# Decoder layer on eight cores: self-attention with the queries on the partitions, its relative term shifted through device memory

## The chip, the cores and the metric

The kernel runs on the eight NeuronCores of one Trainium2 chip. Each core computes one of the eight batch entries; nothing is exchanged between cores. The metric is the device time in microseconds (us) of the slowest core. The engines of a core are TensorE (PE in the profile, its weight loads PEld), VectorE (DVE), ScalarE (ACT), GpSimd (POOL) and SyncE (SP), which issues all DMAs here. Each engine works through its own list of instructions in order and waits on semaphores.

## The reference, cut to what matters

```python
# per core: x (256, 256), 16 heads of 16 features
# self-attention
Q, K, V = heads(LN(x) @ Wq + bq), heads(... Wk ...), heads(... Wv ...)
scores = Q @ K.T / sqrt(16)
rel_idx = clip(pos[None, :] - pos[:, None] + 128, 0, 256)
scores = scores + einsum('bhid,ijd->bhij', Q, rel_table[rel_idx])   # relative term
x = x + (softmax(scores) @ V) @ Wo + bo
# cross-attention to ctx (120, 256), softmax with 1 added to the denominator
x = x + xattn(LN(x), ctx)
# soft mixture of 8 experts with 128 slots each
xn, sn = rmsnorm(LN(x), norm_gamma), rmsnorm(slot_embeds, slot_norm_gamma)
logits = einsum('bnd,esd->bnes', xn, sn)
dispatch, combine = softmax(logits, over tokens), softmax(logits, over slots)
slots = einsum('bnd,bnes->besd', xn, dispatch)
x = x + combine @ (gelu(slots @ w1 + b1) @ w2 + b2)
```

Logits, dispatch and the experts' second product use operands split in a rounded high half and a low half (three products in place of one). All else is float32.

## The kernel before, in words

There is no scheduler: each engine's program is written out by hand, and the order in the file is the order on the engine. X has the 256 tokens as two tiles `t` of 128 partitions. `C` = 2 counts halves of the 256 features. There are four stages.

**Front.** Load x, normalise, transpose (`xt`), project.

**Self-attention.** 16 steps `g` (`PAIRS`). A step takes two blocks of 8 query positions; the partitions of a block are 16 heads x 8 positions, so its score matrix is 128 x 256. The queries stand as block-diagonal arrangements: `q_by_pos` (masked, transposed on PE, split in halves) for the relative term, `q_by_head` for the keys. Per block, `scores(g)` adds in one PSUM region three products of `q_by_pos` with a window of `rel` that is already shifted by position (L110 to L112) and two with `kt` (L1074). Then: `maximum` on DVE (L751), `exponentials` on ACT (L514), `inverse` on DVE (L758), `normalise` on POOL (L369), `transpose_prob` on PE (L1098), `copy_prob` on DVE (L769), and at the end of a token tile `contexts` (L1125), `projection` (L1143), `residual` (L775) and `statistics` of the next layer norm. Score banks alternate between 0 and 1. Between the steps the queues also do the slot embeddings: squares on ACT (L579), `scale_slots` on DVE (L825), transposes and splitting.

**Cross-attention.** Steps 16 to 23: four heads of one token tile each, 120 keys per head, the same chain of engines. Steps 16 to 19 need token tile 0, 20 to 23 tile 1, whose self-attention output must first be projected, added (`residual(0,1)`), normalised, transposed (`normed_t(1)`) and projected to queries (`queries2(1)`).

**Routing and experts.** `routed` makes the tokens' `xn3`, `routed_t` transposes them, `col_logits`, `fill_slots`, `row_logits`; then eight experts, `hidden` (L1342) and `outputs` (L110 to L112). Just ahead of `col_maximum(0)` DVE rounds and splits expert 0's second weight (L934, L956).

SP issues all input loads at the start (x, packs, slot embeddings, two experts), then waits until the self-attention's contexts are done, then loads `b2` and three more experts.

The diff touches nearly the whole of `decoder_layer` from the memory plan to the routing stage, so its functions are named here rather than printed.

## Time and profile before

| | |
|---|---|
| median of 3 runs | 183.11 us (183.1 to 203.33) |
| the profiled execution's own time | 183.03 us |
| span of its slowest core | 181.2 us |
| busy: PE / PEld / DVE / ACT / POOL | 168.4 / 138.9 / 108.0 / 105.4 / 84.5 us |
| instructions | 3724 |
| DMA | 23.14 MB, mean 128 GB/s |

The span is from the first to the last instruction of the slowest core; 1.8 us of the execution's time lie around it. A busy PE means that matmuls are in flight. The busy shares are means over four stages of different kinds, so the prediction reads each stage by itself.

### The profile page before, as it was taken

How to read it: one execution, taken by the hardware profiler on the slowest of the kernel's cores; microseconds unless marked ns; L12 is line 12 of the kernel's file. 1: busy time of each engine (PE TensorE's matmuls, PEld its weight loads, DVE VectorE, ACT ScalarE, POOL GpSimd, SP SyncE). 2: the span in 40 equal slices, each digit the busy share in tenths (PEclk: the TensorE clock that was granted, in tenths of full speed). 3: DMA queues.
4: the chain of work that ended last, by engine and by line, in shares of the span. 5: the costliest groups of instructions: out<-in, count | busy, mean ns of one | idle time of the engine just before them, and what ended most of it. 6: DMA issues, size and time to landing. Idle time of an engine off the chain costs nothing.

```text
span 181.2 us, 3724 instructions; the slowest of 8 cores (178.9 to 181.2 us)
## 1 busy us (share of the span) xinstructions
PE 168.4 (93%) x1420; PEld 138.9 (77%) x1420; DVE 108.0 (60%) x229; ACT 105.4 (58%) x320; POOL 84.5 (47%) x78
## 2 busy tenths in 40 slices
PE   7598999999999999899789949999899999999993
PEld 7386676666576657564558949999899999999992
DVE  1697555656997874689855889713734434325153
ACT  2126547895443345678631179399896696777800
POOL 0466057365693644475713300370065754945910
PEclk9889999999999999999879999999999999999999
DMA  5899999200000000199999200000059999000001
GB/s 87 250 301 313 324 285 330 104 5 0 0 4 0 0 4 0 56 284 282 290 311 328 82 0 4 0 0 4 0 174 316 306 288 308 6 0 4 0 0 58
DMA packets 13825, 23.14 MB, mean 128 GB/s; under 512 B 752, under 2 KB 10736, under 8 KB 13680
## 3 DMA queue, kind: packets, MB, share of 16 engines
q1 hardware_dynamic: 13808, 22.91, 41.0%
q8 instruction: 11, 0.18, 0.4%
q14 instruction: 6, 0.05, 0.1%
HBM read 22.64 MB, written 0.26 MB: 126 GB/s over the span
## 4 chain that ended last, share of the span: by engine, by line
PE 70%; DVE 16%; ACT 5%; issue 2%; POOL 2%; DMA 2%; DVEq 1%
PE banks L1342 16%; PE banks L110 10%; PE banks L1074 8%; PE banks L111 8%; PE banks L112 8%; DVE slot_emb L825 4%; PE banks L1098 3%; ACT prob L514 3%; DVE q_masked L716 2%; PE banks L1007 2%; PE banks L1143 2%; DVE neg_max L751 2%; DMA x_res<-in_x 2%; DVE w_split_lo L956 1%; PE banks L1125 1%
## 5 line engine op out<-in xcount | busy, mean ns | idle before, releaser
L514 ACT ACTIVATE prob<-banks,neg_max 128x256 f32<-128x256 f32 (+1 forms) x64 | 26.0, 420 | 23.1 <-DVE neg_max L751 23.1
L369 POOL TENSOR_TENSOR prob<-prob,rsum 128x512 f32<-128x512 f32 (+2 forms) x24 | 24.8, 1035 | 26.4 <-DVE rsum L758 23.6
L940 DVE TENSOR_TENSOR hid_lo<-banks,hid_hi 128x512 fp32r<-128x512 f32 x16 | 11.1, 692 | 30.3 <-ACT hid_hi L671 30.2
L461 POOL TENSOR_TENSOR w_split_lo<-late_w,w_split_hi 128x2048 fp32r<-128x2048 f32 x4 | 18.3, 4587 | 19.3 <-ACT w_split_hi L676 19.3
L751 DVE TENSOR_REDUCE neg_max<-banks 128x2 f32<-128x512 f32 (+1 forms) x24 | 16.2, 673 | 17.1 <-PE banks L1074 15.2
L461 POOL TENSOR_TENSOR w_split_lo<-early_w,w_split_hi 128x2048 fp32r<-128x2048 f32 x3 | 13.7, 4579 | 18.6 <-DVE w_split_hi L934 13.8
L1074 PE MATMUL banks<-kt,q_by_head 128*64 128x256 f32 x128 | 20.9, 405 | 0.0
L666 ACT ACTIVATE banks<-banks,lasting 128x128 f32<-128x128 f32 x64 | 17.8, 344 | 2.8 <-PE banks L1342 2.5
L110 PE MATMUL banks<-w_split_hi,hid_hi 128*128 128x256 f32 x64 | 18.7, 292 | 0.5 <-issue 0.5
L112 PE MATMUL banks<-w_split_lo,hid_hi 128*128 128x256 f32 x64 | 18.1, 283 | 0.0
L111 PE MATMUL banks<-w_split_hi,hid_lo 128*128 128x256 f32 x64 | 18.1, 283 | 0.0
L1342 PE MATMUL banks<-inp,early_w 128*128 128x128 f32 x128 | 14.9, 275 | 0.0
L1342 PE MATMUL banks<-inp,late_w 128*128 128x128 f32 x128 | 14.9, 275 | 0.0
L1342 PEld LDWEIGHTS banks<-inp,late_w 128*128 128x128 f32 x128 | 14.6, 192 | 0.0
L1342 PEld LDWEIGHTS banks<-inp,early_w 128*128 128x128 f32 x128 | 14.6, 192 | 0.0
L769 DVE COPY prob_t<-banks 128x512 f32<-128x512 f32 (+1 forms) x21 | 14.1, 673 | 0.4 <-PE banks L1098 0.4
L514 ACT ACTIVATION_READ_ACCUMULATOR prob<-banks,neg_max 128x1 f32 x64 | 13.3, 208 | 0.0
L110 PEld LDWEIGHTS banks<-w_split_hi,hid_hi 128*128 128x128 f32 x64 | 12.3, 192 | 0.6 <-issue 0.6
L110 PE MATMUL banks<-rel_hi,q_by_pos_hi 128*128 128x256 f32 x32 | 12.2, 382 | 0.1
L111 PEld LDWEIGHTS banks<-w_split_hi,hid_lo 128*128 128x128 f32 x64 | 12.3, 192 | 0.0
L112 PEld LDWEIGHTS banks<-w_split_lo,hid_hi 128*128 128x128 f32 x64 | 12.2, 191 | 0.0
L110 PEld LDWEIGHTS banks<-rel_hi,q_by_pos_hi 128*128 128x128 f32 x32 | 6.0, 188 | 6.6 <-issue 6.3
(161 smaller groups left out, 397.5 us busy)
## 6 DMA issues: line engine op xcount, KB each, us to landing
early_w<-in_w SPq DMA_DIRECT2D x8, 1024.0 KB, 12.2
late_w<-in_w SPq DMA_DIRECT2D x8, 1024.0 KB, 14.2
slot_emb<-in_slot_embeds SPq DMA_DIRECT2D x1, 1024.0 KB, 14.8
b<-in_b SPq DMA_DIRECT2D x1, 1024.0 KB, 7.1
...
```

Source lines behind the costliest of these rows:

```text
L110: nc.tensor.matmul(out, a.hi, b.hi, start=start, stop=False)
L111: nc.tensor.matmul(out, a.lo, b.hi, start=False, stop=False)
L112: return nc.tensor.matmul(out, a.hi, b.lo, start=False, stop=stop)
L369: nc.gpsimd.tensor_tensor(rows, rows, along(rsum[:, g % ROWS, own], "p (s a) -> p s a", (P, own.stop - own.start, size), a=1), ALU.mult).t ...
L461: nc.gpsimd.tensor_tensor(part.lo[:], w2_of(e), part[:].hi_value(), ALU.subtract).then_inc(w2_lo, 1)
L514: m = nc.scalar.activation(prob[:, r, s * size:(s + 1) * size], score_bank(g)[:, s * size:(s + 1) * size], ACT.Exp, bias=neg_max[:, r, s:s ...
L666: m = nc.scalar.activation(hidden[:, k, :], hidden[:, k, :], ACT.Gelu, bias=b1[:, e, n * HK // 2 + k:n * HK // 2 + k + 1])
L751: nc.vector.tensor_reduce(neg_max[:, g % ROWS, :groups], score_bank(g)[:, :groups * size].rearrange("p (s j) -> p s j", s=groups), AX.X, A ...
L769: nc.vector.tensor_copy(to, transposed).then_inc(pt_ready, 1)
L940: nc.vector.tensor_tensor(part.lo, hidden_bank(e, n), part.hi_value(), ALU.subtract).then_inc(h_lo, 1)
L1074: m = nc.tensor.matmul(bank[g % RING][rows, to], q_by_head[:, c, n].rearrange("p h i -> p (h i)"), kt[:, c, :], start=False, stop=True)
L1342: m = nc.tensor.matmul(bank[4 + (2 * e + n) % 4][:, k % 4 * P:(k % 4 + 1) * P], w1_of(e)[:, c, k * P:(k + 1) * P], inp[:, c, e * SLOTS:(e ...
```

## The change

1. Queries stand on the partitions. A batch `b` (8 of them, `BATCHES`) is 4 heads x 128 queries; each head has a 128 x 256 score matrix. A head pair shares 32 rows of the PE (`tile_position`), and `q_by_parity` holds the queries with the other head of the pair set to zero.
2. The relative term: `straight_products` multiplies the queries by a window of 384 table columns, not shifted. ACT (and DVE in the first three batches) copies it from PSUM to `straight`; SP stores it in device memory (`skew`) and loads it back with a row step one element shorter, which shifts each query's row by its position (`rel`).
3. `add_shifted` on DVE adds `rel` to the scores and takes the extreme in one call, writing `prob`; ACT exponentiates from there.
4. The slots are scaled by POOL (`scale_slots`), without a gamma; both gammas are multiplied into `both_gammas` and applied to the tokens (`xs3`) for the logits, `xn3` is kept for the slots' input.
5. Expert 0's second weight is rounded by DVE after the routing stage's column work and its low half is made by POOL.
6. The order of cross-attention is new on all engines.

```diff
+            def store_straight(b):
+                by_act, by_dve = rel_taken(2 * b + 1)
+                sp.wait_ge(rel_out_act, by_act)
+                sp.wait_ge(rel_out_dve, by_dve)
+                sp.dma_start(skew.ap()[b], straight[:, b % STAGES].rearrange("p h n -> p (h n)")).then_inc(skew_out[b], DMA)
+            def load_shifted(b):
+                sp.wait_ge(skew_out[b], DMA)
+                if b >= STAGES:
+                    sp.wait_ge(added, GH * (b - STAGES + 1))
+                rows = bass.AP(skew, b * P * GH * WINDOW + P - 1, [[GH * WINDOW - 1, P], [WINDOW, GH], [1, S]])
+                sp.dma_start(rel[:, b % STAGES], rows).then_inc(skew_in[b], DMA)
...
+            for b in range(1, BATCHES):
+                store_straight(b)
+                load_shifted(b - 1)
+                if b == 2:
+                    sp.dma_start(slot_emb[:], a["slot_embeds"].rearrange("e s d -> s e d")).then_inc(slots_in, DMA)
...
+            def take_straight(b, par):
+                r = 2 * b + par
+                act.wait_ge(rel_psum, r + 1)
...
+                for i in range(1 if b < BOTH_EVACUATE else 2):
+                    nc.scalar.copy(straight[:, b % STAGES, 2 * i + par, :], rel_banks(r)[i][:, :WINDOW]).then_inc(rel_out_act, 1)
+            for b in range(BATCHES):  
+                for n in range(2):
+                    if b + AHEAD < BATCHES:
+                        take_straight(b + AHEAD, n)
+                    exponentials(b, n)
...
+            def add_shifted(b):
+                dve.wait_ge(s_psum, b + 1)
+                dve.wait_ge(skew_in[b], DMA)
+                if b >= PROBS:
+                    dve.wait_ge(pt_psum, b - PROBS + 1)
+                for j in range(GH):
+                    scores, par = bank[j // 2], j % 2
+                    nc.vector.tensor_tensor_reduce(prob[:, b % PROBS, j, :], scores[:, par * S:(par + 1) * S], rel[:, b % STAGES, j, :], -1.0, BIG,
+                                                   ALU.add, ALU.min, accum_out=neg_peak[:, b % PROBS, j:j + 1]).then_inc(added, 1)
...
+            def straight_products(b, par):
...
+                for i in range(2):
+                    rows = unit_of(b, i, par)
+                    m = nc.tensor.matmul(rel_banks(r)[i][:, :WINDOW], q_by_parity[rows, c, par, columns_of(t)], rel_window[rows, at:at + WINDOW], start=True, stop=True,
+                                         tile_position=(rows.start, 0))
+                m.then_inc(rel_psum, 1)
...
-            round_weights(0)
-            dve.wait_ge(w2_hi_dve, 1)
-            nc.vector.tensor_tensor(w2_split[0].lo[:], w2_of(0), w2_split[0][:].hi_value(), ALU.subtract).then_inc(w2_lo_dve, 1)
             col_maximum(0)
...
             dve.wait_ge(col_psum, EP)
+            round_weights(0)
             round_weights(1)
```

PE in the self-attention loop, of the changed kernel, batch 4 and the start of batch 5. L1133 are the scores, L1116 the 384 wide products, L1152 the transposes of `prob`, L1203 contexts, L1221 the projection.

```order
L1133 MATMUL banks<-kt,q_by_parity 128x256 x3
L1116 MATMUL banks<-rel_window,q_by_parity 128x384 [waits rel_out_dve,rel_out_act,q_ready_dve]
L1116 MATMUL banks<-rel_window,q_by_parity 128x384
L1116 MATMUL banks<-rel_window,q_by_parity 128x384 [waits rel_out_dve,rel_out_act]
L1116 MATMUL banks<-rel_window,q_by_parity 128x384
L1152 MATMUL banks<-consts,prob 128x128 [waits norm_ready,pt_ready]
...
L1203 MATMUL banks<-prob_t,vz 32x128 [waits pt_ready]
L1203 MATMUL banks<-prob_t,vz 32x128 x15
L1221 MATMUL banks<-out,ctx_t 128x256 [waits ctx_ready,q_ready_dve,out_in]
L1221 MATMUL banks<-out,ctx_t 128x256
L1133 MATMUL banks<-kt,q_by_parity 128x256 [waits added]
```

The transposes now stand behind products that wait for ACT's copies, and the scores of batch 5 behind the projection.

DVE before, from the last step of self-attention to the second tile's queries: L751 maxima, L769 copies, L775 the residual, L693 the layer norm, L802 and L809 the second tile's transposed tokens and queries.

```order
L751 TENSOR_REDUCE neg_max<-banks 128x4
L693 TENSOR_SCALAR xn_117<-x_res,mean_var,rstd 128x256
L762 TENSOR_TENSOR den<-den,sums 128x4
L764 RECIPROCAL rsum<-den 128x4
L802 COPY xt_118<-banks 128x2x128
L751 TENSOR_REDUCE neg_max<-banks 128x4
L762 TENSOR_TENSOR den<-den,sums 128x4
L764 RECIPROCAL rsum<-den 128x4
L809 TENSOR_SCALAR qt_119<-banks,xbqs 128x128 x2
L769 COPY prob_t_96<-banks 120x4x128
```

The second tile's queries stood ahead of every copy of cross-attention's transposed probabilities.

PE in cross-attention of the changed kernel, from `contexts(1, 0, 0)` to `cross_scores(5)`; L1174 are cross transposes, L1247 `queries2(1)`, L1165 cross scores.

```order
L1078 MATMUL banks<-consts,xn_113 128x128 [waits xn_ready]
L1078 MATMUL banks<-consts,xn_113 128x128
L1174 MATMUL banks<-consts,xprob 120x128 [waits xnorm_ready,pt_ready]
L1174 MATMUL banks<-consts,xprob 120x128 x3
L1203 MATMUL banks<-prob_t_90,vz_112 32x128 [waits ctx_ready_dve,pt_ready]
L1203 MATMUL banks<-prob_t_90,vz_112 32x128 x7
L1247 MATMUL banks<-xt_114,cross_q 128x128 [waits added,xt2_ready]
L1247 MATMUL banks<-xt_114,cross_q 128x128 x3
L1221 MATMUL banks<-cross_q,ctx_t 128x256 [waits x_ready,ctx_ready_dve]
L1221 MATMUL banks<-cross_q,ctx_t 128x256
L1165 MATMUL banks<-k_by_head,qt_115 128x480 [waits q2_ready_dve] x2
```

Now they stand behind the first tile's last cross transposes, contexts and (for the scores) projection.

## Rows read from the trace of the kernel before

**Rows 1.** The page: busy time by engine, and the chain that ended last.
```profile
PE 168.4 (93%) x1420; PEld 138.9 (77%) x1420; DVE 108.0 (60%) x229; ACT 105.4 (58%) x320; POOL 84.5 (47%) x78
...
PE 70%; DVE 16%; ACT 5%; issue 2%; POOL 2%; DMA 2%; DVEq 1%
```

**Rows 2.** Stretches: width, busy time of each engine, granted clock, DMA share, GB/s.
```profile
17.00:30.00 13.00, 13.00 (x87) 8.59 (x87) 6.39 (x16) 6.64 (x22) 5.62 (x6) 1.00 1.00 313
...
56.00:70.00 14.00, 14.00 (x155) 9.66 (x156) 9.62 (x25) 6.05 (x22) 7.93 (x10) 1.00 0.01 1
...
90.00:97.00 7.00, 6.43 (x58) 4.54 (x57) 3.27 (x12) 2.61 (x7) 0.91 (x3) 0.81 0.98 305
```

**Rows 3.** Timeline, last exponential of step 15 and marks of cross-attention.
```profile
69.68 0.20 ACT L514 ACTIVATION_READ_ACCUMULATOR prob<-banks,neg_max 128x1 f32 x1
...
73.45 0.20 ACT L512 ACTIVATE exp_neg_max<-neg_max 128x4 f32<-128x4 f32 x1 [0.91 <-DVE neg_max L751]
...
75.75 0.42 DVE L775 TENSOR_TENSOR x_res<-banks,x_res 128x256 f32<-128x256 f32 x1
...
77.86 0.41 DVE L693 TENSOR_SCALAR xn<-x_res,mean_var,rstd 128x256 f32<-128x256 f32 x1
...
82.41 0.20 ACT L512 ACTIVATE exp_neg_max<-neg_max 128x4 f32<-128x4 f32 x1 [1.02 <-DVE neg_max L751]
...
83.86 0.21 ACT L512 ACTIVATE exp_neg_max<-neg_max 128x4 f32<-128x4 f32 x1
...
96.08 0.42 DVE L775 TENSOR_TENSOR x_res<-banks,x_res 128x256 f32<-128x256 f32 x1 [1.34 <-PE banks L1143]
```

**Rows 4.** DMA issues: KB each, us from issue to landing.
```profile
early_w<-in_w SPq DMA_DIRECT2D x8, 1024.0 KB, 12.2
slot_emb<-in_slot_embeds SPq DMA_DIRECT2D x1, 1024.0 KB, 14.8
...
lasting<-in_lasting SPq DMA_DIRECT2D x1, 288.0 KB, 11.7
...
out<-result SPq DMA_DIRECT2D x2, 128.0 KB, 1.8
```

**Rows 5.** SP, timeline: the issue of `lasting`.
```profile
6.50 0.64 SPq L309 DMA_DIRECT2D lasting<-in_lasting  x1
```

**Rows 6.** Groups by form: busy us, mean ns of one.
```profile
L369 POOL TENSOR_TENSOR prob<-prob,rsum 128x512 f32<-128x512 f32 x16 | 17.3, 1084 | 23.8 <-DVE rsum L758 23.6
L769 DVE COPY prob_t<-banks 128x512 f32<-128x512 f32 x15 | 10.1, 673 | 0.4 <-PE banks L1098 0.4
```

**Rows 7.** ACT, timeline: exponentials of one step; a copy of 512 and one of 256.
```profile
66.03 0.47 ACT L514 ACTIVATE prob<-banks,neg_max 128x256 f32<-128x256 f32 x1 [1.51 <-DVE neg_max L751]
66.50 0.46 ACT L514 ACTIVATE prob<-banks,neg_max 128x256 f32<-128x256 f32 x1
...
57.31 0.58 ACT L583 CAST slot_t_hi<-banks 128x512 fp32r<-128x512 f32 x1
52.95 0.37 ACT L521 COPY ctx_t<-banks 128x256 f32<-128x256 f32 x1 [0.16 <-PE banks L1125]
```

**Rows 8.** PE, timeline: products of 480, of 256 in two column tiles, of 64 in four.
```profile
80.71 2.58 PE L1077 MATMUL banks<-k_by_head,qt 128*128 128x480 f32 x6
...
67.44 0.65 PE L1074 MATMUL banks<-kt,q_by_head 128*64 128x256 f32 x4
68.02 1.10 PE L1125 MATMUL banks<-prob_t,vz 128*32 128x64 f32 x64
```

**Rows 9.** DVE and PE in routing, timeline.
```profile
101.85 0.40 PE L1281 MATMUL banks<-xt_lo,slot_t_hi 128*128 128x256 f32 x2
102.12 2.71 DVE L956 TENSOR_TENSOR w_split_lo<-early_w,w_split_hi 128x2048 fp32r<-128x2048 f32 x1
...
104.75 1.28 DVE L905 TENSOR_REDUCE col_max<-banks 128x2 f32<-128x512 f32 x2
115.13 1.22 DVE L934 CAST w_split_hi<-early_w 128x2048 fp32r<-128x2048 f32 x1
```

978 lines of the change are left out of this document (504 added, 474 removed).

## The prediction

> **What bounds the kernel now.** I read the page's busy times and chain first [rows 1]: PE is busy for 168.4 of 181.2 us and carries 70% of the chain, DVE 16%. Then the stretches [rows 2]: in self-attention PE is busy all the time at the full clock, 13.00 of 13.00 us and 14.00 of 14.00; from 90 to 97 us it is granted 0.81. So self-attention is bound by PE's products, with one exception that the chain names (DVE, scaling slots). The expert stage is not touched. What the change can move lies before it, and I cut it at three marks, all from one timeline [rows 3]: the last exponential of self-attention ends at 69.9 us (69.68 + 0.20); the last residual of cross-attention starts at 96.1, 26.2 us later; DVE's first column maximum starts at 104.75 [rows 9]. The question for each part: does less work on PE shorten the queue that ends last, or do the queues begin to wait for each other?
>
> **1. First batch.** The relative term can't be used before it has been to device memory and back. ACT's and DVE's copies of batch 0 are ready at about 12.5 us (estimate: front as now, queries and four 384 wide products behind it), but SP's queue is full then: `lasting`, the last small load, is issued at 6.5 and lands 11.7 us later, at 18.2 [rows 4, 5]. At the 313 GB/s of the loading stretch [rows 2] a store of 128 x 1536 floats (0.79 MB) takes 2.5 us and a shifted load (0.52 MB) 1.7 us, and the smallest transfer shown, 128 KB, lands after 1.8 us [rows 4], so each leg has a delay of about 1.4 us besides its data. Store 0 lands at 20.4, store 1 goes between, load 0 lands at 25. Before, the first maximum came at 19. Bounds: 22 (no queue) to 29 (a leg at half the rate). I take 25, as full transfers have run near 300 GB/s.
>
> **2. A batch of self-attention.** Prices per batch. ACT: four exponentials at 0.47 us, and while batches are still being prefetched (0 to 4) four copies of 384, between 0.37 for 256 and 0.58 for 512, so 0.47 [rows 7]; 1.9 + 1.9 us. DVE: four adds with a reduction; the nearest row is an add of a PSUM and an SBUF operand of 128 x 256, 0.42 us [rows 3], and each call issues a second, tiny instruction for the result, so 0.5; bounds 0.42 and 0.85 (two passes). Two copies of `prob_t` at 0.6 to 0.67 [rows 6]. POOL: two normalisations at 1.08 [rows 6]. PE: a product of 480 columns takes 0.86 us (2.58 for six records, two to a product) [rows 8], so 384 takes 0.69 and 256 takes 0.46; two heads lie in different row groups. Four column tiles of 64 did their work in 1.10 us for 32 products, against 32 x 0.115 = 3.7 one after another [rows 8], two tiles of 64 did 0.65 against 0.92. I let a pair run at the price of one: 4 scores 0.9, 4 wide products 1.4, 8 transposes 1.1, total 3.4 us against some 4.8 for the two steps that a batch replaces. Bound above: pairs one after another, 5.7.
>
> The Trainium skill has a rule on each side here. "TensorE: Matmul & The Clock Gate", Part 3, has small products in different row groups running together, about 4 ns apart, which the four tiles bear out nearly and the two tiles only in part. "TensorEngine Tiling (Array Packing)", section PSUM Bottleneck, says that tiling speeds TensorE but not the emptying of PSUM; that speaks against this change, and the next paragraph finds the same from the rows.
>
> ACT, not PE, paces a batch: DVE's inverse of batch b waits for its last exponential, only then come the adds of b+1, and ACT may start after the second add. So a batch costs 0.15 + 2 x 0.5 + 1.9 (exponentials) + 0.94 (the copies between them) = 4.0 to 4.4 us with prefetch, 3.1 to 3.5 without. To that come squares of four slots in batches 2 and 3, each at an exponential's price and a wait of its own (0.55, an estimate), 2.2 us a batch on ACT, nothing hiding them.
>
> **3. Walk to the end of self-attention**, giving the end of each batch's exponentials. Batch 0: 29. Load 2 stands behind the 1 MB of `slot_emb` (3.3 us) and store 3 (which waits for ACT), and lands at 37: batch 2 ends at 41, batch 3 at 47 (squares), batch 4 at 53 (squares). Batches 5 to 7 have no prefetch but three waits that the order on PE makes. Scores 5 stand behind `contexts(0,0,1)` and `projection(0,0)`; these need the copies of batch 3, the contexts (1.1 us), ACT's copy of them (0.4, after exponentials 4) and 0.9 for the projection: batch 5 ends at 60. Then residual, statistics and layer norm on DVE (75.75 to 77.86, so 2.1 us, and 0.4 for the norm itself [rows 3]) and two slot splits at the price of a copy stand ahead of batch 6's adds: 67. In batch 6 the transposes of batch 5 stand behind `queries2(0)`, then come two slot transposes and `contexts(0,1,0)` (1.1) ahead of scores 7: 75. So self-attention ends at 75 against 69.9: **+5.1 us**. Its own bounds: 66, if the three waits vanish and only ACT's rhythm is left (41 + 2 x 6 + 3 x 3.5 = 63.5, plus 2.5 for residual and splits), and 83.
>
> **4. Cross-attention.** Its first groups start earlier than now, but the second token tile comes later. Times from the end of self-attention's last exponential (now in brackets, from [rows 3]). POOL's normalisations of batch 7 end at 2.4, transposes and copies at 4.4, contexts 5.6; cross scores 2 stand behind these on PE, and ACT, done with groups 0 and 1 at 3.3, waits until 7.1. `residual(0,1)` comes at 9.9 (now 5.9). The reciprocal root for its layer norm on POOL delays cross normalisation 1, DVE's copy 1 waits for that, and the layer norm stands behind it: 14.8 (now 8.0). `queries2(1)` on PE stands behind cross transposes 3 and `contexts(1,0,1)`: 19.7. Cross scores 4 also stand behind `projection(1,0)`: 23. ACT starts group 4 at 24.3 (now 12.5), having been idle since 10. Four groups at 1.45 us (82.41 to 83.86, [rows 3]) with POOL and DVE between: 30.6. `inverse_cross(7)` stands behind `routed(0)`; normalise, transpose, copy, contexts, projection: last residual at 37.1, now 26.2: **+10.9 us**. Nothing else covers ACT's idle time. Bound below: +5, if copies and contexts turn out shorter; above +14 with PE at the lower clock, as it had 0.81 already [rows 2].
>
> **5. Routing.** DVE's rounding and splitting (L934, L956: 1.2 and 2.7 us) stood ahead of the first column maximum, which started at 104.75, while its logits were complete at 102.2 (101.85 + 0.40) [rows 9]: 2.5 us go. The rounding of 1.22 us [rows 9] comes back ahead of `row_maximum`, and the chain behind that (row exponentials, last input copy, first Gelu) is not covered: 1.2 to 1.3 us are given back. **-1.2 us.** POOL takes over the low half of expert 0's weight, with two stages of PE work between it and its first use: nothing; if POOL took three times DVE's 2.71 us, it would still be done. The folded gammas add one `xs3` per tile for the logits, and the `xn3` operations fall in DVE's wait for the transposes: nothing, or 0.5 us if they do not.
>
> **Sum**, against the profiled execution's own 183.03 us (span 181.2; the median is 183.11, so the two agree): 183.0 + 5.1 + 10.9 - 1.2 = **197.8 us**, say 198.
>
> **Rivals.**
> A, the forecast: the queues hold each other up as walked; 190 to 204 by the bounds of parts 1 to 4. Chance 0.55.
> B, only the cross-attention waits are real; self-attention runs at ACT's rhythm and ends at 66: 183.0 - 3.9 + 10.9 - 1.2 = 188.8. For it: PE's load per batch is lighter and three engines have slack. 0.16. Its edge towards C lies within 2%.
> C, faster: both walks are too pessimistic; self-attention ends at 66 and cross-attention takes the 26.2 us that it takes now: 183.0 - 3.9 - 1.2 = 177.9. It decides at whether `queries2(1)` can be served about 10 us after self-attention's last exponential; at 14 the gain is gone. For it: cross group 0 starts 3.5 us sooner than now (73.45, [rows 3]). Against: the order puts the second tile's queries behind copies that wait for POOL. 0.12.
> D, slower still: PE's row pairs run one after another (+0.6 to 0.9 us in each of the eight batches, +5), the add takes 0.85 us (+0.7 per batch, some of it covered, +3), or PE has fallen to the lower of its two clock levels after waiting for load 0 (about 7 us with nothing but waits): 206 to 208. 0.17.
>
> **How the numbers follow.** What a measurement of this kernel can tell from no change is about 2%: 179.4 to 186.8. Faster: most of C, 0.10. Same: the rest of C, the low edge of B and a little of A, 0.13. Slower: 0.77. The range 185 to 208 leaves out C and the top of D.
>
> **What would show it.** Right: DVE's first shifted add at 25 us; exponentials 7 ending near 75; ACT idle for over 10 us between cross groups 3 and 4; the last residual 35 us or more after self-attention; column maximum right behind its logits. Wrong: an ACT that never waits in batches 5 to 7 (then B or C), a DMA share near 1.0 from 20 to 60 us with adds waiting for `rel` (then the memory trip sets the pace: at half the rate, 8.4 us a batch, self-attention would end near 90), or an add far from 0.5 us.

## Result: 226.1 us against 183.1, and the profile after

The changed kernel took 226.07 us (median of 4 runs, 224.91 to 227.22); the kernel before took 183.11. The ratio is 1.2327 with a 95% interval of 1.2282 to 1.2373. The prediction said 198.0 with a range of 185 to 208: the sign was right, the size was 28 us short. The profiled execution took 225.76 us, the span of its slowest core is 223.8. In some executions one die shows a lower clock than the other, whatever the kernel; the ratios here leave those out, and where too few were left a median stands with its spread alone.

The first lines of the page after, which answer to [rows 1]:

```profile
span 223.8 us, 3432 instructions; the slowest of 8 cores (213.7 to 223.8 us)
PE 183.7 (82%) x1232; PEld 147.4 (66%) x1232; DVE 97.1 (43%) x266; ACT 109.8 (49%) x332; POOL 86.5 (39%) x81
PEclk9755596555555667967857855899999999999999
```

PE has 188 matmul records fewer than before and is busy for 15 us more. The clock row says why: from the third slice of 5.6 us to the 25th it is mostly 5 to 7 tenths. Here are stretches of the changed kernel. A row gives the stretch, its width, the busy times of PE, PEld, DVE, ACT and POOL with their records, and ends with the granted clock, the DMA share and GB/s:

```profile
12.00:32.00 20.00, 20.00 (x72) 12.54 (x68) 5.13 (x14) 4.33 (x10) 1.13 (x2) 0.59 0.88 259
45.00:58.00 13.00, 9.52 (x64) 5.55 (x63) 4.35 (x20) 7.71 (x27) 7.34 (x10) 0.50 0.54 147
58.00:72.00 14.00, 10.96 (x68) 7.03 (x66) 5.63 (x20) 7.57 (x27) 8.65 (x10) 0.50 0.73 195
98.00:112.00 14.00, 7.38 (x48) 4.39 (x48) 5.71 (x16) 3.15 (x18) 2.22 (x5) 0.74 0.66 195
126.00:140.00 14.00, 10.08 (x60) 7.15 (x61) 5.84 (x18) 6.46 (x31) 4.53 (x7) 0.56 0.00 1
```

From 12 to 32 us PE was never idle and yet ran at 0.59, nearly the lower of its two levels (1.2 against 2.4 GHz); [rows 2] has 1.00 for self-attention before. The two stretches in the middle of self-attention stand at 0.50.

The three marks of the prediction, in the changed kernel's own rows (start, duration, engine, line, operation, and in brackets the idle time ahead of it and what ended that):

```profile
32.23 0.41 DVE L821 CUSTOM_DVE_ANT_0 prob<-banks,rel 128x256 f32<-128x256 f32 x1
93.32 0.19 ACT L572 ACTIVATION_READ_ACCUMULATOR prob<-prob,neg_peak 128x1 f32 x1
123.81 0.20 ACT L581 ACTIVATE exp_neg_max<-neg_max 128x4 f32<-128x4 f32 x1 [17.05 <-DVE neg_max L837]
139.09 0.42 DVE L857 TENSOR_TENSOR x_res<-banks,x_res 128x256 f32<-128x256 f32 x1 [6.13 <-PE banks L1221]
145.87 0.69 DVE L983 TENSOR_REDUCE col_max<-banks 128x2 f32<-128x512 f32 x1 [0.40 <-PE banks L1364]
```

The first shifted add comes at 32.2 us (predicted 25), the last exponential of self-attention ends at 93.5 (predicted 75, before 69.9), the last residual of cross-attention starts 45.6 us after that (predicted 37.1, before 26.2), and the first column maximum at 145.9, right behind its logits as predicted. So of the 28 us that are missing, 18.5 lie in self-attention, 8.5 in cross-attention and 1 behind them.

One execution holds an experiment of its own. The eight cores have the same program and the same kind of data, yet not the same clock:

```profile
core 2: 223.8 us, clock 0.777
core 3: 213.7 us, clock 0.847
```

On core 3 the stretch from 12 to 32 us has 0.83 and the stretch from 45 to 58 has 0.80:

```profile
12.00:32.00 20.00, 17.29 (x82) 10.57 (x78) 7.67 (x27) 8.74 (x24) 2.61 (x4) 0.83 0.92 298
45.00:58.00 13.00, 7.90 (x57) 4.82 (x56) 6.59 (x27) 9.71 (x34) 7.70 (x10) 0.80 0.76 200
```

and its timeline has the same three marks at other times:

```profile
27.35 0.41 DVE L821 CUSTOM_DVE_ANT_0 prob<-banks,rel 128x256 f32<-128x256 f32 x1
83.54 0.19 ACT L572 ACTIVATION_READ_ACCUMULATOR prob<-prob,neg_peak 128x1 f32 x1
129.54 0.42 DVE L857 TENSOR_TENSOR x_res<-banks,x_res 128x256 f32<-128x256 f32 x1 [5.36 <-PE banks L1221]
```

Its first add comes 4.9 us sooner and its last exponential 9.8 us sooner, with no instruction different; from there to the last residual it takes 45.8 us, as core 2 does. A share of the miss is therefore the clock's, in self-attention at least. Over all eight cores self-attention ends between 83.7 and 93.5 us and the distance from there to the last cross residual is 43.4 to 46.7, so a few us between two profiles mean little unless their clocks are compared too. Which share is the clock's, and why it fell, was the question for the experiments.

The batches have a rhythm of their own. The exponentials of the eight batches end at 36.2, 43.1, 49.6, 59.6, 66.2, 76.8, 83.7 and 93.5 us on core 2: distances of 6.9, 6.6, **10.0**, 6.6, **10.6**, 6.9, **9.8**, against a forecast of 6 to 8. Here is what paces one of the 6.6 us batches:

```profile
45.18 0.86 ACT L546 COPY straight<-banks 128x384 f32<-128x384 f32 x2 [1.42 <-PE banks L1116]
46.09 1.65 PE L1116 MATMUL banks<-rel_window,q_by_parity 32*128 32x384 f32 x4 [1.02 <-ACT straight L546]
47.67 1.97 PE L1152 MATMUL banks<-consts,prob 128*128 128x128 f32 x8
47.79 0.86 ACT L546 COPY straight<-banks 128x384 f32<-128x384 f32 x2 [0.76 <-PE banks L1116]
48.53 0.52 ACT L572 ACTIVATE prob<-prob,neg_peak 128x256 f32<-128x256 f32 x1
```

PE does the second pair of wide products (1.65), the transposes of the batch before (1.97), then scores and the next first pair (to be seen at 52.95 below, 2.1 us), and waits 1.0 for ScalarE's copy: that is 6.6 us within 0.1, and all of it but the copy is PE time at 1.2 GHz. And here is what stands between batches 2 and 3:

```profile
51.08 1.94 PE L1203 MATMUL banks<-prob_t,vz 128*32 128x128 f32 x32 [1.44 <-DVE prob_t L833]
52.95 0.80 PE L1133 MATMUL banks<-kt,q_by_parity 32*128 32x256 f32 x2
55.07 0.42 DVE L821 CUSTOM_DVE_ANT_0 prob<-banks,rel 128x256 f32<-128x256 f32 x1 [3.97 <-PE banks L1133]
```

`contexts(0,0,0)` (L1203) waits 1.44 us for VectorE's copies, works 1.94, and only then come the scores of batch 3. That is 3.4 us more than in a batch without it, the difference of 10.0 and 6.6.

### The profile page after: what moved, and what is told of

Read it like the earlier page. It is cut to its first block and busy times, and to the rows that moved or that the text cites. A ratio compares the mean times of both kernels' runs of the same rounds, so it can differ in the third digit from the quotient of the medians.

```text
span 223.8 us, 3432 instructions; the slowest of 8 cores (213.7 to 223.8 us)
## 1 busy us (share of the span) xinstructions
PE 183.7 (82%) x1232; PEld 147.4 (66%) x1232; DVE 97.1 (43%) x266; ACT 109.8 (49%) x332; POOL 86.5 (39%) x81
## 5 line engine op out<-in xcount | busy, mean ns | idle before, releaser
L1116 PE MATMUL banks<-rel_window,q_by_parity 32*128 32x384 f32 x64 | 23.3, 858 | 7.0 <-ACT straight L546 5.0
L405 POOL TENSOR_TENSOR prob<-prob,rtotal 128x512 f32<-128x512 f32 x16 | 16.4, 1042 | 24.6 <-DVE rtotal L828 24.5
L516 POOL TENSOR_TENSOR w_split_lo<-early_w,w_split_hi 128x2048 fp32r<-128x2048 f32 x4 | 19.1, 4786 | 16.3 <-DVE w_split_hi L1012 11.1
L572 ACT ACTIVATE prob<-prob,neg_peak 128x256 f32<-128x256 f32 x32 | 16.0, 506 | 11.1 <-DVE neg_peak L821 11.1
L546 ACT COPY straight<-banks 128x384 f32<-128x384 f32 x26 | 11.5, 481 | 18.8 <-PE banks L1116 18.7
L833 DVE COPY prob_t<-banks 128x512 f32<-128x512 f32 x16 | 10.7, 681 | 19.3 <-PE banks L1152 19.3
L1116 PEld LDWEIGHTS banks<-rel_window,q_by_parity 32*128 32x128 f32 x64 | 8.1, 294 | 14.8 <-ACT straight L546 9.6
L821 DVE CUSTOM_DVE_ANT_0 prob<-banks,rel 128x256 f32<-128x256 f32 x32 | 11.7, 421 | 13.0 <-PE banks L1133 13.0
L1203 PE MATMUL banks<-prob_t,vz 128*32 128x128 f32 (+1 forms) x192 | 11.2, 396 | 6.9 <-DVE prob_t L833 4.3
L1152 PEld LDWEIGHTS banks<-consts,prob 128*128 128x128 f32 x64 | 11.4, 205 | 8.2 <-issue 5.4
L1152 PE MATMUL banks<-consts,prob 128*128 128x128 f32 x64 | 14.2, 393 | 2.3 <-POOL prob L405 2.3
L1174 PE MATMUL banks<-consts,xprob 128*120 128x128 f32 x32 | 7.9, 405 | 7.9 <-POOL xprob L413 7.9
```

Of the source, the lines that this page charges most:

```text
L405: nc.gpsimd.tensor_tensor(rows, rows, along(rtotal[:, b % PROBS, pair], "p (s a) -> p s a", (P, 2, S), a=1), ALU.mult).then_inc(norm_ready, 1)
L516: nc.gpsimd.tensor_tensor(part.lo[:], w2_of(e), part[:].hi_value(), ALU.subtract).then_inc(w2_lo, 1)
L546: nc.scalar.copy(straight[:, b % STAGES, 2 * i + par, :], rel_banks(r)[i][:, :WINDOW]).then_inc(rel_out_act, 1)
L572: m = nc.scalar.activation(rows, rows, ACT.Exp, bias=neg_peak[:, b % PROBS, j:j + 1], scale=-1.0, accum_out=total[:, b % PROBS, j:j + 1])
L821: nc.vector.tensor_tensor_reduce(prob[:, b % PROBS, j, :], scores[:, par * S:(par + 1) * S], rel[:, b % STAGES, j, :], -1.0, BIG, ALU.add, ...
L1116: m = nc.tensor.matmul(rel_banks(r)[i][:, :WINDOW], q_by_parity[rows, c, par, columns_of(t)], rel_window[rows, at:at + WINDOW], start=True ...
```

## The experiments

All run on eight cores. The table comes first; "self" is where the last exponential of self-attention ends and "cross" the distance from there to the start of the last cross residual, both in us on the slowest core of the profiled execution. The granted clock is that of the same core in two stretches. Each row is one core of one execution; the median is over all executions, the ratios below are the measure of a kernel's time.

| kernel | median | self | cross | clock 12 to 32 | clock 32 to 58 |
|---|---|---|---|---|---|
| before | 183.1 | 69.9 | 26.2 | 1.00 | 1.00 |
| changed | 226.1 | 93.5 | 45.6 | 0.59 | 0.57 |
| full_rows | 222.7 | 90.1 | 46.1 | 1.00 | 1.00 |
| no_trip | 224.8 | 93.6 | 45.3 | 0.59 | 0.57 |
| warm_front | 219.7 | 87.6 | 45.2 | 0.85 | 0.50 |
| warm_all | 212.8 | 82.5 | 41.3 | 0.96 | 0.76 |
| second_first | 218.1 | 87.0 | 38.4 | 0.76 | 0.57 |
| scores_first | 215.5 | 81.1 | 48.1 | 0.66 | 0.74 |
| late_copies | 225.0 | 93.2 | 45.9 | 0.59 | 0.56 |
| orders_only | 208.2 | 84.1 | 37.5 | 0.58 | 0.57 |
| orders_warm | 202.3 | 74.7 | 39.3 | 0.91 | 0.87 |
| orders_warm_all | 196.6 | 77.7 | 35.7 | 0.66 | 0.87 |
| orders_no_trip | 203.8 | 78.7 | 38.1 | 0.74 | 0.80 |

**full_rows.** The row groups are dropped from both products:

```diff
-                    m = nc.tensor.matmul(rel_banks(r)[i][:, :WINDOW], q_by_parity[rows, c, par, columns_of(t)], rel_window[rows, at:at + WINDOW], start=True, stop=True,
-                                         tile_position=(rows.start, 0))
+                    m = nc.tensor.matmul(rel_banks(r)[i][:, :WINDOW], q_by_parity[:, c, par, columns_of(t)], rel_window[:, at:at + WINDOW], start=True, stop=True)
...
-                        m = nc.tensor.matmul(bank[i][:, par * S:(par + 1) * S], q_by_parity[rows, c, par, columns_of(t)], kt[rows, c, :], start=True, stop=True,
-                                             tile_position=(rows.start, 0))
+                        m = nc.tensor.matmul(bank[i][:, par * S:(par + 1) * S], q_by_parity[:, c, par, columns_of(t)], kt[:, c, :], start=True, stop=True)
```

> Changed kernel in which every straight product and every score product uses all 128 rows of PE instead of a row group of 32 (the sum then runs over all eight heads of a parity, so the output is another one; count, columns and order of all instructions are the same). At one clock this is more PE work: two products of a pair can no longer share the array, so by the full-clock prices 0.69 and 0.46 us a batch costs PE 5.7 us instead of 3.4. Theory CLOCK (products of 32 rows keep PE at the lower of its two clocks although PE is busy, 0.59 granted from 12 to 32 us and 0.50 in the batches, and the doubled times stand in the chain of each batch): the granted clock from 12 to 85 us rises to 0.9 or more, transposes and contexts halve, self-attention's last exponential ends near 80 to 86 us instead of 93.5, total 208 to 218 us. Theory QUEUES (the waits of the order on the queues set the pace and the clock only follows from PE's waits): the clock stays where it is in the batches, the added PE work lies in front of the scores, total 228 to 245 us. Theory TRIP (device memory sets the pace): 226 within 2%.

Measured: 222.74 us, ratio to before 1.2178 (1.2135 to 1.2220).

```profile
12.00:32.00 20.00, 19.05 (x81) 13.80 (x81) 6.99 (x23) 7.37 (x20) 2.17 (x3) 1.00 0.87 278
45.00:58.00 13.00, 9.94 (x69) 6.99 (x70) 6.19 (x26) 9.36 (x35) 8.07 (x10) 1.00 0.57 180
```

With 128 rows in place of 32 the clock is 1.00 from 12 to 58 us, in the same order and with the same waits; PE is busy for 9.94 of 13 us in the second stretch, about as in the changed kernel (9.52). From 32 to 58 us it is 1.00 on all eight cores, where the changed kernel's have 0.57 to 0.84. With about the same idle time, it is the rows that made the clock's difference there. Behind 58 us it falls in this kernel too (0.88, then 0.61 from 72 to 85), so the clock theory's 0.9 up to 85 us did not hold to the end. The time hardly moved, less than that theory had: what the clock gave, the doubled products took back, and the batches still lie 6.4 to 6.7 us apart where nothing else stands between. The queue theory's 228 to 245 did not come.

**no_trip.** Stores, loads and their waits are taken out:

```diff
-                dve.wait_ge(skew_in[b], DMA)
+                by_act, by_dve = rel_taken(2 * b + 1)
+                dve.wait_ge(rel_out_act, by_act)
+                dve.wait_ge(rel_out_dve, by_dve)
...
-                    nc.vector.tensor_tensor_reduce(prob[:, b % PROBS, j, :], scores[:, par * S:(par + 1) * S], rel[:, b % STAGES, j, :], -1.0, BIG,
+                    nc.vector.tensor_tensor_reduce(prob[:, b % PROBS, j, :], scores[:, par * S:(par + 1) * S], straight[:, b % (STAGES + 1), j, :S], -1.0, BIG,
```

> Changed kernel without the way through device memory: DVE adds the first 256 columns of the unshifted product from SBUF as soon as they are copied (so the relative term is that of a wrong position), eight stores and eight loads are gone, the slot embeddings are loaded behind the small loads. TRIP (store and load set the pace, as the walk of the prediction had it for batches 0 to 3): the first add comes 3 us or more sooner than 32.2 us, batches 0 to 3 each gain a microsecond or more, self-attention ends near 80, total below 212 us. CLOCK and QUEUES: the first add already waited for PE and not for a load, so little moves; total 219 to 226 us, with the granted clock from 12 to 32 us as low as now (0.55 to 0.65).

Measured: 224.80 us, ratio 1.2222 (1.2164 to 1.2281), about 1% below the changed kernel's; on a core with the same clock the last exponential ends at 93.6 with 10.5 MB less moved. The way through device memory costs about 2 of the 43 us.

**before_routing.** The routing part of the change alone, put into the kernel before:

```diff
-            round_weights(0)
-            dve.wait_ge(w2_hi_dve, 1)
-            nc.vector.tensor_tensor(w2_split[0].lo[:], w2_of(0), w2_split[0][:].hi_value(), ALU.subtract).then_inc(w2_lo_dve, 1)
             col_maximum(0)
...
+            round_weights(0)
             round_weights(1)
             row_maximum(0)
...
-            for e in range(1, E):
+            for e in range(E):
                 split_weights(e)
```

> Kernel before with one part of the change alone: the rounding of expert 0's second weight is moved from ahead of the first column maximum to ahead of the row maximum, and its low half goes from DVE to POOL. By the prediction's part 5: 2.5 us gained at the column maximum, 1.2 to 1.3 given back ahead of the row maximum, net -1.2 us: 181.9 us. Rival: DVE's rounding ahead of the row maximum is hidden, since the row logits come later than DVE is ready: -2.5 us, 180.6. Rival: the start of the routing is not what the experts wait for (the weights' low half on POOL comes late, or PE is behind): 183.1 within 0.3.

Measured: 182.10 us against 183.24 on the same chip, ratio 0.9931 (0.9910 to 0.9952): -1.1 us where -1.2 was forecast.

```profile
96.52 0.42 DVE L775 TENSOR_TENSOR x_res<-banks,x_res 128x256 f32<-128x256 f32 x1 [1.34 <-PE banks L1141]
102.73 0.69 DVE L905 TENSOR_REDUCE col_max<-banks 128x2 f32<-128x512 f32 x1 [1.34 <-PE banks L1279]
113.39 2.35 DVE L934 CAST w_split_hi<-early_w 128x2048 fp32r<-128x2048 f32 x2
115.65 2.35 DVE L923 TENSOR_REDUCE row_max<-banks 128x1 f32<-128x1024 f32 x2
```

From the last residual to the column maximum it is 6.2 us instead of 8.7, so 2.5 are gained; to the row maximum 19.1 instead of 20.2 (116.27 before, less 96.08), so 1.1 are left. Both halves of part 5 stand. As a difference from before it is under the 2% that the prediction called the least it could tell, but its interval leaves out 1.

**bench_rows and bench_low.** Products ahead of the kernel before, nothing waiting in between:

```diff
+            full_rows(16)
+            row_groups((0, 1), 16)
+            full_rows(17)
+            row_groups((0,), 24)
+            full_rows(18)
+            row_groups((0, 1, 2, 3), 16)
+            full_rows(19)
```

> Kernel before with a stretch of PE work put ahead of its first transpose, all float32 with 384 columns and no waits in between: 16 products on 128 rows, 16 pairs on row groups 0 and 1, 17 on 128 rows, 24 single ones on row group 0, 18 on 128 rows, 16 quadruples on all four row groups, 19 on 128 rows. CLOCK: PE is busy throughout, and the granted clock falls towards 0.5 in the stretches of pairs and singles and comes back in the stretches on 128 rows; a pair then takes 1.3 us, at the full clock 0.69. If the clock stays at 1.0 through the pairs, the low clock of the changed kernel has another cause (waits). Quadruples: at the full clock if what counts is how many rows are in use together, at the lower one if it is the size of the single product. Also the price of a pair against a single one: 1.0 times if they run together, 2.0 if not.

Core 6 is one of two whose clock reached 1.00 in the dense stretches; the six others had 0.81 there. Its pairs, the 128 row products behind them, its single ones and its quadruples, L1003 being products on 128 rows and L1009 those on 32:

```profile
17.06 10.59 PE L1009 MATMUL banks<-bench 32*128 32x384 f32 x64
27.58 11.23 PE L1003 MATMUL banks<-bench 128*128 128x384 f32 x34
38.74 25.12 PE L1009 MATMUL banks<-bench 32*128 32x384 f32 x48
78.03 10.60 PE L1009 MATMUL banks<-bench 32*128 32x384 f32 x128
```

```profile
23.00:27.00 4.00, 4.00 (x28) 2.43 (x26) 0.00 (x0) 0.00 (x0) 0.00 (x0) 1.00 0.95 279
45.00:50.00 5.00, 5.00 (x9) 2.66 (x8) 0.00 (x0) 0.00 (x0) 0.00 (x0) 0.50 0.00 0
70.00:73.00 3.00, 3.00 (x11) 1.78 (x10) 0.00 (x0) 0.00 (x0) 0.00 (x0) 1.00 0.00 0
```

16 pairs take 10.59 us, 0.66 each; 17 products on 128 rows take 11.23, 0.66 each; 16 quadruples take 10.60. A pair has the price of one product, as part 2 let it. Pairs and quadruples held 1.00 (0.81 on the six other cores), single products fell to 0.50 with PE busy all the time, and 128 row products brought it back. So pairs did not pull a full clock down here, which the changed kernel seemed to say. The second run asked what they do when the clock is low already.

```diff
+            full_rows(16)
+            row_groups((0,), 24)
+            row_groups((0, 1), 32)
+            row_groups((0, 1, 2, 3), 16)
+            full_rows(17)
...
+            for _ in range(96):
+                nc.tensor.transpose(bank[0][:, :P], bench[:, :P], ident)
+            full_rows(18)
+            row_groups((0,), 24)
...
+            full_rows(19)
```

> Kernel before with another stretch of float32 work put ahead, without waits: 16 products of 384 on 128 rows; 24 single ones on row group 0 (which the first such run saw fall to 0.5); then 32 pairs, 16 quadruples, 17 on 128 rows; 96 transposes of 128 x 128; 18 on 128 rows; 24 single ones; 96 transposes; 19 on 128 rows. CLOCK WITH MEMORY: from 0.5 the pairs don't come back to 1.0 (32 pairs then take 1.3 us each, 41 us), though the first such run showed pairs hold 1.0 for 10.6 us once it is up; quadruples or at the latest the 128 row products bring it back. ROWS ALONE would have pairs at 1.0 or at 0.5 whatever stood before them. Transposes: at the full clock after 128 row products if they count as such; and from 0.5 behind the singles they show whether they raise it.

On its slowest core the singles, pairs and quadruples make one row of the timeline,

```profile
18.14 84.57 PE L1009 MATMUL banks<-bench 32*128 32x384 f32 x304
```

and two stretches of it, one of the pairs and one of the quadruples, read:

```profile
60.00:85.00 25.00, 25.00 (x81) 16.18 (x80) 0.00 (x0) 0.00 (x0) 0.00 (x0) 0.50 0.00 1
95.00:100.00 5.00, 5.00 (x56) 3.65 (x52) 0.00 (x0) 0.00 (x0) 0.00 (x0) 0.81 0.02 3
```

The 32 pairs ran at 0.50 from their first to their last, some 40 us by their price at that clock; the quadruples behind them raised it at 92 us. In these two runs pairs keep a full clock in a stream without gaps, but do not raise a low one.

The changed kernel starts from a low one. Its clock fell at 8 to 9 us while PE waited for the layer norm, as it did in the kernel before a little earlier; in the kernel before, 128 row products had it at 1.0 again from 11 us, in the changed one the pairs begin at 11.07. The pairs are not alone, though. Behind the first eight wide products stand others on 128 rows:

```profile
16.32 3.78 PE L1088 MATMUL banks<-xt,keys 128*128 128x256 f32 x8
```

On core 2 these left the clock at 0.50, and it came up only at about 28 us, in the next block of such products (22.90 to 29.3). On core 3 the same instructions, from 16.07, brought it to 0.82 in the mean of 18 to 20 us and 1.00 from 20. On core 0 the clock had not fallen at all. So in the front the cores differ in when 128 row products bring the clock back, and why they differ no run shows. In the batches that follow, pairs, transposes and waits leave it at 0.50 for long stretches on every core.

"TensorE: Matmul & The Clock Gate" of the Trainium skill, Part 1, says that the gate follows how busy PE has been. Here busy is not enough: 20.00 of 20.00 us, at 0.59.

**warm_front and warm_all.** Products of zeros on 128 rows, first only ahead of 9 us, then also in PE's waits further on:

```diff
-            keep_warm(WARM, bank[1])
+            keep_warm(WARM + 6, bank[1])
...
                 transpose_tile(bank[2 + t], xn, t).then_inc(xt_psum, 1)
+                keep_warm(6 if t == 0 else 2, bank[1])
...
-                    for par in range(2):
-                        straight_products(b + AHEAD, par)
+                    straight_products(b + AHEAD, 0)
+                    keep_warm(4, bank[6][:, 384:])
+                    straight_products(b + AHEAD, 1)
...
+            keep_warm(6, bank[6][:, 384:])
             transpose_prob(7)
```

> Changed kernel with 14 more products of zeros (128 x 128, on all rows) in PE's waits ahead of 9 us: 6 behind the first ten, 6 behind the first transposed tile, 2 behind the second. In the changed kernel PE waited 1.36 and 1.42 us there, and its granted clock fell from 1.0 to 0.5 at 8 to 9 us, as it did at 7 to 8 in the kernel before; there it was 1.0 again from 11 us, in the changed kernel it stayed at 0.5 through the products of 32 rows. Theory CLOCK WITH MEMORY (pairs of 32 row products keep the clock they find but don't raise it): if the clock is 1.0 when the first pair starts at 11 us, it stays there to 32 us; the first add comes at 26 to 28 us instead of 32.2, and what follows depends on whether the batches keep it: if they do, self-attention's last exponential at 76 to 80 us and total 203 to 212; if they lose it within two batches, total 218 to 222. Theory ROWS ALONE (products of 32 rows pull the clock down wherever it stands): 0.5 again by 14 us, total 226 within 1%.

Measured: 219.70 us, ratio 1.1980 (1.1948 to 1.2012). The clock is 0.99 to 1.00 from 6 to 26 us, with the pairs in between. Then it falls:

```profile
25.00:26.00 1.00, 0.89 (x4) 0.27 (x4) 0.00 (x0) 0.00 (x0) 0.00 (x0) 0.99 1.24 322
26.00:28.00 2.00, 0.00 (x0) 0.00 (x0) 1.01 (x5) 0.54 (x3) 0.00 (x0) 0.50 0.91 236
```

```profile
28.52 2.07 PE L1133 MATMUL banks<-kt,q_by_parity 32*128 32x256 f32 x8 [2.63 <-DVE neg_peak L821]
```

PE waits 2.63 us for the first adds, and they for load 0. The clock falls here as this wait begins, and on the seven other cores between 26 and 30 us. This is the place that rival D named, and the batches that follow did not bring the clock back before 58 us.

> As the run with zeros in the front, and in each batch four such products between the two wide pairs, where PE waits about 1 us for ScalarE's copy (in batches 5 to 7 behind the scores), and 42 more in six waits of cross-attention. Every other instruction and its order is the changed kernel's. It separates the clock from the queues, since the pairs stay pairs. CLOCK: granted clock above 0.9 from 12 to 98 us; a batch with prefetch then has about 4.2 to 4.8 us instead of 6.5 (PE's chain of second pair 1.65, transposes 1.97, scores and first pair 2.1 and a copy of 0.9 halves but for the copy), self-attention's last exponential at 76 to 80 us, last cross residual 37 to 40 us after it, total 200 to 207 us, near the prediction's 198. QUEUES: with the clock up, the batches still take 6 us or more and self-attention ends after 88; total 218 or more. If the zeros cost PE more than they give, total above 226.

Measured: 212.81 us, ratio 1.1485 (1.1426 to 1.1544), 13.3 less than the changed kernel by the medians and 15.4 by the ratios, by nothing but zeros (42 of them in six waits of cross-attention, of which the diff shows one). It is not the 200 to 207 of the clock theory, but the clock wasn't up throughout either: 0.63 from 32 to 45 and 0.64 from 58 to 72. The first add comes within 1.1 us of part 1's number, and waits for its load as part 1 said:

```profile
26.11 0.42 DVE L821 CUSTOM_DVE_ANT_0 prob<-banks,rel 128x256 f32<-128x256 f32 x1 [1.65 <-DMA rel<-skew]
```

Where the clock stood at 1.00, another engine set the pace. Batch 4 of this run ends 5.62 us after batch 3 (51.77 to 57.39), and ScalarE is busy for 5.49 of them (its column of the rows below), while PE waits for its copy:

```profile
52.00:54.00 2.00, 1.05 (x8) 0.86 (x8) 1.92 (x9) 1.91 (x9) 2.00 (x3) 1.00 1.05 301
54.00:56.00 2.00, 1.42 (x9) 0.87 (x10) 0.56 (x4) 1.97 (x8) 1.48 (x2) 1.00 0.75 262
54.58 0.91 PE L1116 MATMUL banks<-rel_window,q_by_parity 32*128 32x384 f32 x4 [1.53 <-ACT straight L546]
```

**second_first.** In cross-attention the second token tile's projection, transposes and queries go ahead:

```diff
             cross_scores(2)
+            projection(0, 1)
             transpose_cross(0)
             cross_scores(3)
-            projection(0, 1)
+            normed_t(1)
             transpose_cross(1)
+            queries2(1)
+            cross_scores(4)
+            cross_scores(5)
             transpose_cross(2)
             contexts(1, 0, 0)
-            normed_t(1)
             transpose_cross(3)
             contexts(1, 0, 1)
-            queries2(1)
             projection(1, 0)
-            cross_scores(4)
-            cross_scores(5)
```

> Changed kernel with another order in cross-attention alone: on PE the projection of the second token tile comes right behind cross scores 2, its transposes ahead of cross transposes 1, its queries and cross scores 4 and 5 ahead of cross transposes 2; DVE's context copy, residual, statistics, layer norm and queries move up to match. The prediction's part 4 said that this order costs 10.9 us because the second tile's queries stand behind transposes that wait for GpSimd. If so: ScalarE's idle time ahead of group 4 (17 us in the changed kernel) shrinks to 8 to 12, the last residual comes 38 to 41 us after self-attention's last exponential instead of 45.6, total 218 to 222. CLOCK (the chain of small steps at half clock costs as much in any order): total 224 or more. Self-attention is not touched: its last exponential stays at 93.5.

Measured: 218.05 us, 212.43 to 224.55 over 6 runs whose cores differed in clock (0.73 to 0.87), so no interval. Within the profiled execution the distance is clear: 38.4 us from the last exponential to the last residual instead of 45.6, and group 4 starts 8.8 us after group 3 has ended (101.8 to 110.56), not 17. Two things beside the order differ between the profiles. The clock over that distance is 0.78 here and 0.69 in the changed kernel, which has a share in the 7.2 us that no run takes apart. And self-attention, whose instructions are the same, ended at 87.0 and not at the 93.5 that was expected, with 0.76 instead of 0.59 in the front; that part of the 218 us is the clock's, not the order's.

**scores_first and late_copies.** The first moves the contexts behind the scores, the second moves ScalarE's second copies behind the exponentials:

```diff
+                if b == 3:
+                    contexts(0, 0, 0)
...
                 if b:
                     transpose_prob(b - 1)
-                if b == 2:
-                    contexts(0, 0, 0)
```

Scores 3 and its wide products are issued ahead of these lines in the loop's turn b = 3. In the same way the other two groups go from turn 4 to 5 and from 6 to 7.

> Changed kernel with contexts(0,0,0), contexts(0,0,1) with projection(0,0), and contexts(0,1,0) on PE behind the scores and wide products of batches 3, 5 and 7 instead of ahead of them (ScalarE's copy of the contexts goes between the exponentials of batch 5). In the changed kernel the batches 3, 5 and 7 end 10.0, 10.6 and 9.8 us behind their forerunners, the others 6.5 to 6.9. Theory ORDER (contexts ahead of the scores hold those three batches up, which the prediction's walk had for batch 5 at a third of the price, not at all for 3): each of the three loses 2 to 3 us, self-attention ends 6 to 9 us sooner on a core with the same clock, total 217 to 221. Theory CLOCK ALONE (PE is the bound at 1.2 GHz, so it makes no difference in which order it does the same work): within 1.5 us, total 224 to 227.

Measured: 215.48 us, ratio 1.1728 (1.1673 to 1.1783), 10.6 us off the changed kernel (11 by the ratios), a little more than expected. The batches of its profile end 6.8, 5.4, 6.4, 7.3, 4.1, 7.9 and 8.4 us apart: batch 3 took 6.4 instead of 10.0 and batch 5 4.1 instead of 10.6. Part of that is again the clock, 0.74 from 45 to 58 us instead of 0.50; that it is higher because PE waits less is argued, not shown.

```diff
-                for n in range(2):
-                    if b + AHEAD < BATCHES:
-                        take_straight(b + AHEAD, n)
-                    exponentials(b, n)
+                if b + AHEAD < BATCHES:
+                    take_straight(b + AHEAD, 0)
+                exponentials(b, 0)
+                exponentials(b, 1)
+                if b + AHEAD < BATCHES:
+                    take_straight(b + AHEAD, 1)
```

> Changed kernel in which ScalarE copies the second pair's wide products behind both exponentials of the batch instead of between them. In the changed kernel ScalarE waits 0.76 us there for PE's second pair, then copies 0.86, and only then comes the second half of the exponentials. ORDER: the exponentials end 1.6 us sooner in batches 0 to 4, DVE's inverse with them, up to 1.5 us a batch, self-attention ends 5 us sooner. CLOCK ALONE: PE's own chain (second pair, transposes of the batch before, scores and first pair, 1.65 + 1.97 + 2.1 us at 1.2 GHz, and one copy of 0.9 in between) is the 6.6 us of a batch, so the exponentials end sooner but the batches keep their distance: within 1.5 us, total 224 to 227.

Measured: 224.98 us, 221.40 to 225.46, with no interval. The batches of its profile lie 6.6 us apart at a clock of 0.50 (41.1 to 47.7, 57.6 to 64.2), as in the changed kernel. At 1.2 GHz PE's chain sets the pace and ScalarE's order doesn't matter.

**orders_warm, orders_only, orders_warm_all, orders_no_trip.** Combinations of the edits above.

> All that the runs pointed to in one kernel: zeros in the front and between the wide pairs of a batch, ScalarE's second copies behind the exponentials, contexts behind the scores of batches 3, 5 and 7, and the second token tile first in cross-attention. If the causes are apart and add up: -13 for the clock, some 6 for the contexts, 1 to 3 for the copies, 6 for cross-attention: 197 to 203 us, near the prediction's 198, though not by its own reasons. If they are one cause seen thrice (a better order lets PE wait less, so the clock rises by itself): 203 to 210. Still slower than before in either case.

Measured: 202.31 us, ratio 1.0968 (1.0938 to 1.0998), inside the range for causes that add up (197 to 203).

> The three changes of order (second copies behind the exponentials, contexts behind the scores of batches 3, 5 and 7, second token tile first in cross-attention) without any added zeros. If the order's part is its own: the 10.6 us of the contexts and some 6 of cross-attention add up, 208 to 211 us, and the zeros in the run with both (202.3) are worth 6 to 9. If the order only helped through the clock: the clock is 0.9 here without zeros, and the time 202 to 205.

Measured: 208.16 us, ratio 1.1320 (1.1243 to 1.1397), the order's own part as expected; the clock of its profile is 0.57 from 32 to 58 us, not 0.9.

> As the run with zeros and the three changes of order, with 32 more products of zeros in five waits of batch 6 and cross-attention. There the clock was 0.76 to 0.82 from 58 to 126 us. CLOCK: it comes to 0.95, the chain from the last exponential to the last residual shrinks from 39.3 to 35 to 37 us, total 197 to 200, the prediction's 198 for its order with pairs at the full clock. If the zeros stand in the way of what PE is waited for: 202 or more.

Measured: 196.58 us, ratio 1.0729 (1.0705 to 1.0753). Three of the stretches, where the changed kernel has 0.50, 0.50 and 0.63:

```profile
45.00:58.00 13.00, 11.87 (x116) 8.14 (x114) 7.18 (x29) 12.65 (x48) 8.66 (x12) 1.00 0.74 230
58.00:72.00 14.00, 10.70 (x93) 8.88 (x92) 8.91 (x32) 5.61 (x20) 11.91 (x13) 0.88 0.83 242
72.00:85.00 13.00, 11.45 (x129) 8.72 (x127) 8.58 (x27) 6.73 (x30) 5.98 (x8) 1.00 0.59 210
```

The front of this profile is a warning. The zeros stand there as in warm_front, and the clock is 1.00 up to 13 us, but on this core it falls during the first pairs and reads 0.50 from 14 to 16 us with PE busy throughout. The whole stretch reads:

```profile
12.00:32.00 20.00, 19.90 (x77) 12.78 (x74) 6.26 (x19) 5.03 (x12) 1.13 (x2) 0.66 0.89 272
```

In orders_no_trip two cores lose it at the same place. On the 13 other cores of these two profiles the pairs kept 1.00. So pairs keep a full clock mostly, not always; what sets the three cores apart is not shown.

> As the run with zeros and the three changes of order, without the stores and loads of device memory (the relative term is then that of a wrong position, as in the first run of this kind). In the changed kernel taking them away gave nothing beyond a per cent, since the first add waited for PE. Here the first add waited 2.25 us for its load. If the trip now sets the first batch: self-attention ends 2 to 3 us sooner, total 199.5 to 200.5. If later batches wait for it too: 195 to 198. If nothing: 202.

Measured: 203.81 us, 198.62 to 213.94; no gain over 202.3 can be seen, though the spread is wide. Whether the trip would cost once everything else is mended stays open.

These runs give the shares, taken from the ratios to before at 183.2 us. The orders alone take **18.4 us** off the changed kernel, and zeros on top of them **10.8**. The other way round, zeros first (warm_all) give **15.4** and the orders then 13.8; the zeros of the two are not quite the same ones. So of the 29.3 us between the changed kernel and the best form of it, 11 to 15 are the clock's and 14 to 18 the order's, and the order's share holds a part of the clock's, since the clock of the slowest core rose from 0.777 to 0.842 with it. The best form is still 13.4 us above the kernel before. In its profile, of an execution of 200.24 us, self-attention ends 7.8 us later than before and the cross distance is 9.5 us longer; what makes up this rest no run takes apart.

**before_spread**, a version that is faster than both kernels (1% faster than the one before): the routing part, and VectorE's scaling of the slots spread over the steps.

```diff
-                for j in {8: (0,), 9: (1,), 10: (2, 3)}.get(g, ()):
+                for j in {8: (0,), 9: (1,), 10: (2,), 11: (3,)}.get(g, ()):
                     scale_slots(j)
```

> Kernel before with the routing part of the change (182.1 us alone) and VectorE's scaling of the slot embeddings spread over steps 8 to 11 (two experts in each) instead of 8, 9 and four in 10. The chain of before showed it: step 10 took 5.2 us instead of 2.4 to 2.8, with 3.40 us of scaling ahead of a copy. If PE waits for that: -1.0 to -1.7 us, 180.4 to 181.1. If PE only uses the time for the contexts that it has to do anyway (1.96 us, in the same step), 0 to -0.5: 181.6 to 182.1.

Measured: 181.18 us, ratio to before 0.9898 (0.9879 to 0.9917): 2 us faster than before and 0.9 more than the routing alone, close to the first forecast (180.4 to 181.1) and outside the second.

## Why the prediction was wrong, step by step

**Part 1, first batch at 25 us: missed, for want of the clock.** It was 32.2 on core 2. The add did not wait for its load, as part 1 had it, but stood on VectorE behind a copy that waited for PE, whose front ran at the lower clock:

```profile
31.59 0.73 DVE L775 TENSOR_SCALAR q_by_parity<-banks,queries,consts 128x128 f32<-128x128 f32 x2 [1.66 <-PE banks L1088]
```

Where the clock was up (warm_all) it came at 26.1 and did wait for the load.

**Part 2, the price of a batch: the prices held at the full clock, the pacing engine failed with the clock.** A pair costs as much as one product (0.66 us), and so does a quadruple. The prediction took this from rows of column tiles (128*64 and 128*32 in [rows 8]) while the change uses row groups; the bench run settles it for row groups. It bears out "TensorE: Matmul & The Clock Gate" of the Trainium skill, Part 3, that small products in different row groups run together. The other rule, of "TensorEngine Tiling (Array Packing)" of the Trainium skill, section PSUM Bottleneck, that tiling does not speed the emptying of PSUM, shows in the changed kernel only as the 1.0 us that PE waits for ScalarE's copy in 6.6. An add comes every 0.35 us (45.12, 45.47, 45.81 in the timeline), not 0.5; two copies take 0.86 where 0.94 was taken; exponentials follow each other at 0.50.

But the step "ACT, not PE, paces a batch", at 4.0 to 4.4 us, failed: at 1.2 GHz PE's chain of 6.6 us paces it. The step is right where the clock is up: in batch 4 of warm_all, at 1.00, ScalarE is busy for 5.49 of 5.62 us, four squares of slots among them, for which the forecast would add 2.2 us to its 4.0 to 4.4. The zeros of that batch run while PE would wait for ScalarE anyway. The prediction took PE's prices from rows at the full clock and carried the lower level only as rival D, at 206 to 208; it gave no reason why the clock should stay up in self-attention.

**Part 3, the walk: this step failed twice.** It added up to 75, measured 93.5. The clock is about one half: core 3, at 0.83 and 0.80, ended at 83.7. Of the other half, most is an oversight in the walk, which the printed order shows: scores 3 stand behind `contexts(0,0,0)`, and the walk gave batch 3 squares but no contexts. It also priced the contexts ahead of scores 5 and 7 at 1.1 us, without the 1.44 that they wait for VectorE's copies. Moving them behind the scores took 10.6 us off the kernel, a part of it by the clock that rose with it.

**Part 4, cross-attention: the mechanism held, the size was 8.5 us short.** ScalarE idled for 17.05 us between groups 3 and 4 (the forecast had 14), because the second tile's queries stand behind transposes that wait for GpSimd; bringing them forward gave 38.4 instead of 45.6, with a somewhat higher clock. The lower clock has a share in the miss: warm_all has 41.3 in place of 45.6, at a clock of 0.90 over that distance instead of 0.69. The 4.2 us between 41.3 and the forecast are not explained. "+14 with PE at the lower clock" was the upper bound given, and +19.4 came.

**Part 5, routing: right**, by the experiment on it alone (-1.1 against -1.2).

**The rivals.** D had the right cause among three, at the wrong price: "PE has fallen to the lower of its two clock levels after waiting for load 0". In the changed kernel it had fallen before that on seven of eight cores, between 8 and 10 us, and what mattered is that the batches kept it low or lost it again. So its price isn't one stretch but most PE steps from there through cross-attention. B and C did not come. The range left out this end because D was added up as small separate mishaps (+5, +3) on top of the walk, and none of them was carried through the walk's PE steps.

The runs near the prediction's 198 (196.6 and 202.3) do not vindicate it: they have another order than the one that it walked.
